# A vision-transformer block on one core: four buffers in the second layer norm, its normalising on ScalarE, tile 0's similarities in halves, two table pieces in each attention step

### What does this kernel compute?

```python
def ref(x, ...):                      # 32 images of 96x96, patches of 16x16: 32 x 36 = 1152 tokens, 256 wide
    h = patches @ W.T + b + pos_embd
    h = h + attention(layernorm(h))   # 16 heads of 64, 4 K/V heads, RMS norm of q and k, window 16, within an image
    h = h + ffn(layernorm(h))         # the second layer norm
    return h

def ffn(x, w_q, bn_gamma, bn_beta, keys, down_embed, up_embed):
    q = x @ w_q                                         # 16 chunks of 128
    q = (q - mean(q)) * rsqrt(var(q) + eps) * gamma + beta   # mean, var over all tokens
    sim = einsum(q, keys)                               # 2 x 8 heads x 64 keys
    sx, ix = top_k(sim[0], 8); sy, iy = top_k(sim[1], 8)
    scores, pk = top_k(all 64 sums sx + sy, 8)
    indices = ...                                       # 8 of 4096 experts for each head
    h = softmax(scores) * gelu_new(x . down_embed[indices])
    return sum over picks of h * up_embed[indices]
```

### What does the change do?

- Table pieces: two in each of the steps 2 to 8 (before: two in steps 2 to 6, three in 7 and 8). The last pair goes behind: its high parts into step 9 on ScalarE, its low parts on VectorE between the last `copy_o` and the last residual.
- Second layer norm: four PSUM banks and four `xnt` buffers in place of two; TensorE transposes tiles three ahead; VectorE takes statistics one tile ahead and forms only `shift = -mean * rstd`; ScalarE writes `xnt = rstd * x + shift`.
- Similarities of tile 0: the first half (512 columns) is computed after `key_constants(2)` and copied at once, the second half stays behind `key_constants(3)`; VectorE takes the first half's maxima ahead of `key_weights_low(3)` and its indices behind `constants_low(1)`. Counts of the semaphores follow.

```diff
--- before.py
+++ after.py
...
-        xnt = sb("xnt", [128, 2, DIM + 1], fp32, p4)
...
+        xnt = sb("xnt", [128, 4, DIM + 1], fp32, p5)
...
+        TOKEN_BANKS = (3, 0, 7, 6)
 
         def table_pieces(step):
-            first = 2 * (step - 2) + (step == NG - 3)
-            count = 0 if step < 2 or step > NG - 3 else 3 if step > NG - 5 else 2
-            return [(n // 2, n % 2) for n in range(first, first + count)]
+            return [(step - 2, 0), (step - 2, 1)] if 1 < step < NG - 2 else []
...
+                if t == 3:
+                    pe.wait_ge(h2_ready, NG)
+                if t > 3:
+                    pe.wait_ge(xn_ready, t - 3)
                 for f in range(FC):
-                    last = nc.tensor.transpose(ps[:, 3 * (1 - t % 2), f * 128:(f + 1) * 128],
+                    last = nc.tensor.transpose(ps[:, TOKEN_BANKS[t % 4], f * 128:(f + 1) * 128],
                                                hT[:, f, t * 128:(t + 1) * 128], ident[:])
...
             attend_group(NG - 1)
+            token_tile(2)
             for t in range(NT):
                 covariance_tile(t)
-                if t + 2 < NT:
-                    token_tile(t + 2)
+                if t + 3 < NT:
+                    token_tile(t + 3)
...
-            for j in range(2, 4):
-                key_weights(j)
-                key_constants(j)
+
+            def similarities_half(t, half, bank):
+
+                cols = slice(half * 512, half * 512 + 512)
+                if t == 0:
+                    pe.wait_ge(keyw_low, 2 * half + 2)
+                for f in range(FC):
+                    for n, (px, pw) in enumerate(((0, 0), (0, 1), (1, 0))):
+                        mm(ps[:, bank, :], xr[:, t % 2, px, f, :], keyw[:, pw, f, cols], start=f == 0 and n == 0, stop=False)
+                if t == 0:
+                    pe.wait_ge(const_low, half + 1)
+                return mm(ps[:, bank, :], minus_one[:], const_row[:, cols], start=False, stop=True)
 
             def similarities(t, bank):
 
                 pe.wait_ge(xr_ready, t + 1)
-                for half in range(2):
-                    cols = slice(half * 512, half * 512 + 512)
-                    if t == 0:
-                        pe.wait_ge(keyw_low, 2 * half + 2)
-                    for f in range(FC):
-                        for n, (px, pw) in enumerate(((0, 0), (0, 1), (1, 0))):
-                            mm(ps[:, bank + half, :], xr[:, t % 2, px, f, :], keyw[:, pw, f, cols], start=f == 0 and n == 0, stop=False)
-                    if t == 0:
-                        pe.wait_ge(const_low, half + 1)
-                    last = mm(ps[:, bank + half, :], minus_one[:], const_row[:, cols], start=False, stop=True)
-                last.then_inc(sim_ready, 1)
-
+                similarities_half(t, 0, bank)
+                similarities_half(t, 1, bank + 1).then_inc(sim_ready, 1)
+
+            key_weights(2)
+            key_constants(2)
+            pe.wait_ge(minus_ready, 1)
+            pe.wait_ge(xr_ready, 1)
+            similarities_half(0, 0, 0).then_inc(sim_ready, 1)
+            key_weights(3)
+            key_constants(3)
...
-            similarities(0, 6)
+            similarities_half(0, 1, 7).then_inc(sim_ready, 1)
             similarities(1, 2)
...
                     copy_weights(6)
                     copy_weights(4)
+                    table_high(WCH - 1, 0)
+                    table_high(WCH - 1, 1)
                     copy_weights(5)
...
+            def normalise_tile(t):
+
+                act.wait_ge(shift_ready, t + 1)
+                if t == 0:
+                    act.wait_ge(ones_ready, 1)
+                if t > 3:
+                    act.wait_ge(xn_back, t - 3)
+                A(xnt[:, t % 4, 0:DIM], ps[:, TOKEN_BANKS[t % 4], 0:DIM], ACT.Identity, bias=shift2[:, t % 2:t % 2 + 1],
+                  scale=rstd2[:, t % 2:t % 2 + 1]).then_inc(xn_ready, 1)
...
             copy_pt(NG - 1)
             copy_o(NG - 1)
+            normalise_tile(0)
+            normalise_tile(1)
             copy_weights(7)
-            for t in range(NT - 1):
-                tokens_high(t)
+            for t in range(2, NT):
+                tokens_high(t - 2)
+                normalise_tile(t)
+            tokens_high(NT - 2)
...
             key_weights_high(2)
+            act.wait_ge(sim_ready, 1)
+            copy_sims_half(0, 0, 0).then_inc(sim_copied, 1)
             key_weights_high(3)
             constants_high(1)
+            act.wait_ge(sim_ready, 2)
+            copy_sims_half(0, 1, 7).then_inc(sim_copied, 1)
...
-            def normalise_tile(t):
+            def shift_tile(t):
 
                 dve.wait_ge(rstd2_ready, t + 1)
-                if t == 0:
-                    dve.wait_ge(ones_ready, 1)
                 if t > 1:
-                    dve.wait_ge(xn_back, t - 1)
-                V.tensor_scalar(xnt[:, t % 2, 0:DIM], ps[:, 3 * (1 - t % 2), 0:DIM], mv2[:, t % 2, 0:1], rstd2[:, t % 2:t % 2 + 1],
-                                ALU.subtract, ALU.mult).then_inc(xn_ready, 1)
+                    dve.wait_ge(xn_ready, t - 1)
+                V.scalar_tensor_tensor(shift2[:, t % 2:t % 2 + 1], mv2[:, t % 2, 0:1], -1.0, rstd2[:, t % 2:t % 2 + 1],
+                                       ALU.mult, ALU.mult).then_inc(shift_ready, 1)
...
-            normalise_tile(0)
-            normalise_tile(1)
+            shift_tile(0)
+            shift_tile(1)
             copy_o(NG - 1)
+            table_low(WCH - 1, 0)
+            table_low(WCH - 1, 1)
             residual(NG - 1)
+            tile_statistics(2)
             for t in range(2, NT):
-                tile_statistics(t)
+                if t + 1 < NT:
+                    tile_statistics(t + 1)
                 tokens_low(t - 2)
-                normalise_tile(t)
+                shift_tile(t)
...
             constants_low(0)
             scale_keys(3)
             key_weights_low(2)
+            top_scores(0, range(FH))
             key_weights_low(3)
             constants_low(1)
-
-            def top_scores(t, cs=range(NC2)):
-
-                dve.wait_ge(sim_copied, t + 1)
-                for c in cs:
-                    last = V.max(best_s[:, c, :], sims(t)[:, c, :])
-                if c == NC2 - 1:
-                    last.then_inc(tops_ready, 1)
-
-            def top_places(t):
-
-                dve.wait_ge(tops_ready, t + 1)
-                if t:
-                    dve.wait_ge(topi_kept, t)
-                for c in range(NC2):
-                    last = V.max_index(best_i[:, c, :], best_s[:, c, :], sims(t)[:, c, :])
-                last.then_inc(topi_ready, 1)
+            top_places(0, range(FH))
...
-            top_scores(0)
-            top_places(0)
+            top_scores(0, range(FH, NC2))
+            top_places(0, range(FH, NC2))
```

More of the change, by code:

```diff
@@ L47 @@
 CHAIN_AT = 182912
+BIAS_AT = 134784
 def vit_block(nc, x_t, tok_w, tok_b, pos, ident_in, bias_in, wq_in, wkv_in, wo_in, qw_in, kw_in,
@@ L150, in vit_block @@
         sb("below", [128, CHAIN_AT - P2_AT], mybir.dt.uint8, p4)
-        xnt = sb("xnt", [128, 2, DIM + 1], fp32, p4)
+        sb("above_bias", [128, 2 * (DIM + 1)], fp32, p4)
         cov = sb("cov", [128, FC, DIM + 1], fp32, p4)
@@ L157, in vit_block @@
         p4.close()
+        p5 = ExitStack()
+        sb("below_bias", [128, BIAS_AT - P2_AT], mybir.dt.uint8, p5)
+        xnt = sb("xnt", [128, 4, DIM + 1], fp32, p5)
+        p5.close()
         p2 = ctx
@@ L165, in vit_block @@
         rstd2 = sb("rstd2", [128, 2], fp32, p2)
+        shift2 = sb("shift2", [128, 2], fp32, p2)
         qsq = sb("qsq", [128, NC2], fp32, p2)
@@ L257, in vit_block @@
         wqt_ready, wqt_copied, wqt_copied_dve = sem("wqt_ready"), sem("wqt_copied"), sem("wqt_copied_dve")
-        ones_ready, token_major, stats_ready, mv_ready = (sem(n) for n in ("ones_ready", "token_major", "stats_ready", "mv_ready"))
+        ones_ready, shift_ready, token_major, stats_ready, mv_ready = (sem(n) for n in ("ones_ready", "shift_ready", "token_major", "stats_ready", "mv_ready"))
         veps_ready, rstd2_ready, xn_ready, xn_back = (sem(n) for n in ("veps_ready", "rstd2_ready", "xn_ready", "xn_back"))
@@ L496, in token_tile @@
                     pe.wait_ge(v_ready, NG)
-                if t > 1:
-                    pe.wait_ge(xn_ready, t - 1)
+                if t == 3:
+                    pe.wait_ge(h2_ready, NG)
+                if t > 3:
+                    pe.wait_ge(xn_ready, t - 3)
                 for f in range(FC):
-                    last = nc.tensor.transpose(ps[:, 3 * (1 - t % 2), f * 128:(f + 1) * 128],
+                    last = nc.tensor.transpose(ps[:, TOKEN_BANKS[t % 4], f * 128:(f + 1) * 128],
                                                hT[:, f, t * 128:(t + 1) * 128], ident[:])
@@ L509, in covariance_tile @@
                 for f in range(FC):
```

(49 more changed lines are left out.)

### Where does the old version spend its time?

The page is one execution under the profiler, slowest core; times in us unless marked ns, Lnnn a source line. Parts: engine busy times, 40 slices in busy tenths (PEclk is TensorE's granted clock), DMA queues, the critical chain, the costliest instruction groups (busy, mean ns, idle before and its releaser), DMA issues.

```text
span 564.4 us, 18239 instructions
## 1 busy us (share of the span) xinstructions
PE 515.3 (91%) x7684; PEld 458.8 (81%) x7684; DVE 440.5 (78%) x1359; ACT 296.8 (53%) x736; POOL 186.9 (33%) x145
## 2 busy tenths in 40 slices
PE   5969899999999989889886697999999999999987
PEld 3948778888888877768675696999999989898987
DVE  1757857888888877565599999989898999997530
ACT  1535977888888866112355434554535454453320
POOL 0032445345554350122202406061524251606050
PEclk9995999999999988999997897999999999999999
DMA  8996000000000010000000000000000000000000
GB/s 293 360 420 225 2 1 2 2 1 2 1 1 2 1 39 1 1 0 2 1 2 3 2 2 3 11 5 8 7 2 14 3 13 2 13 12 5 12 3 20
DMA packets 8314, 21.16 MB, mean 37 GB/s; under 512 B 1341, under 2 KB 6589, under 8 KB 7721
## 3 DMA queue, kind: packets, MB, share of 16 engines
q1 hardware_dynamic: 7224, 18.33, 9.0%
q10 hardware_dynamic: 1008, 1.68, 0.8%
HBM read 18.82 MB, written 1.18 MB: 35 GB/s over the span
## 4 chain that ended last, share of the span: by engine, by line
PE 60%; DVE 23%; issue 7%; ACT 5%; POOL 3%; DMA 1%; SPq 0%; DVEq 0%; POOLq 0%; ACTq 0%
PE ps L658 11%; PE ps L605 8%; PE ps L334 7%; PE ps L396 7%; PE ps L359 5%; DVE act_h L1510 4%; DVE onehot_lo L1485 3%; PE ps L387 3%; DVE best_i L1414 3%; PE ps L642 3%; PE ps L376 2%; PE ps L544 2%; PE ps L414 2%; PE ps L587 2%; PE ps L410 2%
## 5 line engine op out<-in xcount | busy, mean ns | idle before, releaser
L658 PE MATMUL ps<-ah,tables 128*128 128x128 f16 x1152 | 103.9, 221 | 1.0 <-DVE hT L1516 0.7
L605 PE MATMUL ps<-xh,tables 128*128 128x128 f16 x1152 | 100.2, 221 | 2.4 <-ACT act_h L936 2.4
L658 PE MATMUL ps<-al,tables 128*128 128x128 f16 x576 | 99.8, 221 | 0.2 <-issue 0.2
L605 PE MATMUL ps<-xl,tables 128*128 128x128 f16 x576 | 98.7, 221 | 0.0
L605 PEld LDWEIGHTS ps<-xh,tables 128*128 128x128 f16 x1152 | 90.0, 99 | 4.1 <-ACT act_h L936 2.7
L658 PEld LDWEIGHTS ps<-ah,tables 128*128 128x128 f16 x1152 | 90.2, 99 | 2.3 <-issue 1.3
L1660 POOL TENSOR_TENSOR al<-act_h,ah 128x1024 f16<-128x1024 f32 x36 | 75.4, 2126 | 43.1 <-ACT ah L944 43.1
L936 ACT ACTIVATE act_h<-ps,hscale 128x512 f32<-128x512 f32 x72 | 49.2, 687 | 49.7 <-PE ps L605 48.9
L1580 POOL TENSOR_TENSOR rinv<-rmsv,half_neg 108x8 f32<-108x8 f32 (+1 forms) x33 | 48.1, 1480 | 78.2 <-DVE rmsv L1052 78.1
L764 ACT ACTIVATE sm<-sm,nmax 108x108 f32<-108x108 f32 x176 | 65.2, 375 | 15.7 <-DVE nmax L1075 15.7
L1510 DVE SCALAR_TENSOR_TENSOR act_h<-ps,ascale,act_h 128x512 f32<-128x512 f32 x72 | 49.4, 743 | 17.0 <-PE ps L642 17.0
(11 more groups left out here) (174 smaller groups left out, 1011.2 us busy)
## 6 DMA issues: line engine op xcount, KB each, us to landing
tables<-in_down SPq DMA_DIRECT2D x1, 4096.0 KB, 29.1
tables<-in_up SPq DMA_DIRECT2D x1, 4096.0 KB, 36.6
xT<-in_x_t SPq DMA_DIRECT2D x6, 576.0 KB, 11.0
wq<-in_ffn_wq SPq DMA_DIRECT2D x1, 2048.0 KB, 24.3
out<-hT SPq DMA_DIRECT2D x9, 128.0 KB, 2.1
wq<-in_wq ACTq DMA_DIRECT2D x1, 1024.0 KB, 9.9
wo<-in_wo SPq DMA_DIRECT2D x1, 1024.0 KB, 19.2
tokw<-in_tok_w SPq DMA_DIRECT2D x6, 128.0 KB, 9.0
```

Source lines behind the costliest of these rows:

```text
L605: last = mm(ps[:, k % 2, i * 128:(i + 1) * 128], halves[:, k, part * WN + w0:part * WN + w0 + 128], x[:, f, ds(t * 128, 128)], start=f == ...
L658: last = mm(ps[:, 6 + f, 0:128], halves[:, WCH + 1 + c // HG, part * WN + w0:part * WN + w0 + 128], a[:, buf, c, :], start=c == 0 and n == ...
```

### What were the times without the change?

| | |
|---|---|
| median of 3 runs | 566.48 us (565.68 to 567.34) |
| the profiled execution's own time | 566.32 us |
| its span | 564.4 us |
| mean granted TensorE clock | 0.966 |
| busy: TensorE, VectorE, ScalarE, GpSimd | 515.3, 440.5, 296.8, 186.9 us |
| chain that ended last, by engine | PE 60%, DVE 23%, issue 7%, ACT 5%, POOL 3% |
| one table piece | 1.21 us on VectorE (L1204), 1.15 us on ScalarE (L793) |
| one tile of the second layer norm on TensorE | 0.89 us covariance (L510), 0.22 us transpose back (L517), 0.23 us next tile's transpose (L500) |
| one tile of it on VectorE | 0.43 us bn_stats, 0.18 us bn_aggr, 0.16 us variance, 0.38 us `tokens_low`, 0.54 us normalise |
| one tile of it on GpSimd, on ScalarE | 0.55 us rstd, 0.38 us `tokens_high` |
| granted clock, 204.0 to 207.6, 207.6 to 212.0, 212.0 to 216.0, 216.0 to 292.0 us | 1.00, 0.60, 0.59, 1.00 |
| VectorE's 16 maxima and 16 index searches of tile 0 | 2.14 and 3.21 us, from 276.26 us |

### What was predicted before the run?

Chained waits were taken to bound the kernel at the end of attention and in the second layer norm. Table pieces 3.3 us, layer norm 3.0 us and halves 0.3 us sum to 6.6 us, giving 560.0 us, range 557.5 to 563.5.

### What happened to the run time?

New time over old: 0.9891, so faster.

| | before | after |
|---|---|---|
| time, median of 5 runs each | 566.48 us (564.1 to 567.34) | 560.17 us (558.1 to 562.23) |
| ratio, 95% interval | | 0.9891 (0.9851 to 0.993) |
| span of the profiled execution | 564.4 us | 558.4 us |
| mean granted TensorE clock | 0.966 | 0.972 |

What follows compares the result with a forecast made beforehand.

Steps and rivals of the forecast that it cites:

- the wait that swallows the halves: Tile 0's picks: the softmax sum waits for ScalarE's exponentials, so about 3 us saved on VectorE gain only 0.3 us.
- The layer norm's pace: Second layer norm: four buffers overlap the serial work, and TensorE and VectorE set about 1.45 us a tile, from 1.95 us.
- the table term: End of attention: two gaps shrink about 1.3 us each, the clock returns 1.2 us, ScalarE loses 0.5 us; together 3.3 us.
- the clock would hold: Behind the second gap ahead of the scores: with a shorter wait the clock no longer falls to 0.6, returning 1.2 us.
- The layer norm term: Second layer norm: six tiles gain 0.5 us each, 3.0 us in all; the first tiles gain nothing.
- The lead was kept to the end: Stages after tile 0's picks: they keep the 6.6 us, since these picks still set the start of the experts.
- The way to the other side: End of attention and layer norm: ScalarE's added work delays the last P copy and each xh; 568 us, chance of slower 0.03.
- The extra hop: Second layer norm: the added step over shift holds the tile at 1.95 us, part of the case for 568 us.

### Why was the prediction right in the sum, and wrong in its terms?

The forecast was 560.0 us, 6.6 us less, and the measured median is 560.17 us. Three terms made the sum: 3.3 us from the table pieces, 3.0 us from the layer norm, 0.3 us from tile 0's similarities in halves. The traces show 4.5, 1.7 and 0.0 us, 6.2 us in all. The waits of the table pieces and the wait that swallows the halves were the ones named. The layer norm's pace was reasoned wrongly, and the table term was too small. That the sum came out is luck in part: misses of +1.2, -1.3 and -0.3 us nearly cancelled. The time is also no sharp test, as the ratio's interval of 0.9851 to 0.993 allows a gain of 4 to 8 us.

**The main cause is the placement of the table pieces.** Three pieces in steps 7 and 8 of attention made ScalarE wait for VectorE's low part ahead of the copies of Q and K. With two pieces in each of the steps 2 to 8, the last pair put into step 9, and nothing else changed, the kernel took 560.6 us beside 564.95 us of the kernel before (ratio 0.9908, interval 0.9865 to 0.9952), and from the output product of step 6 on, attention ended 4.51 us earlier, the same as the 4.50 us of the whole change.

**The table term was 3.3 us and measured 4.5 us.** It was added up from 1.3 us for each of the two gaps ahead of the scores, 1.2 us for the clock, less 0.5 us for two pieces put ahead of the last copy of P. The first gap shrank by 1.3 us, as forecast. The second shrank by 1.9 us instead of 1.3 us, because the forecast took the 2.7 us of an ordinary step as what stays, and step 9, which has no projections, comes down from 4.0 us to 2.11 us. With the low clock gone, the stretch from the start of step 9's scores to the end of its output product shrank by 2.0 us instead of 1.2 us: the forecast counted the scores alone (4.28 us for 2.71 us), but four weight transposes behind them (1.11 us for 0.66 us) and the P transposes (2.87 us for 1.69 us) lay in the same stretch at 0.60; of these 3.2 us, 2.0 us reached the chain, and TensorE waits for other engines twice there now (0.78 and 1.04 us). Against this, the two pieces ahead of the last copy of P gave back 1.1 us instead of 0.5 us: the eight transposes that this copy needs end at 218.36 us and it starts at 219.44 us, and the lead of 5.3 us ahead of that copy is 4.3 us behind it. The 0.3 us that are left are small differences in step 8 (0.1 us) and behind that copy (0.2 us).

**That the clock would hold was right, and its cause was tested.** Before the change TensorE stood idle for 2.22 us ahead of step 9's scores, and the granted clock was 0.60 behind it, which lies between its two levels, 2.4 GHz (1.00) and 1.2 GHz (0.50); with the table pieces placed anew and 0.31 us of idle time it stayed at 1.00. With the 512 KB load of the keys taken out of that stretch in the kernel before (DMA share 0.01 instead of 0.44) the scores still took 4.37 us at a clock of 0.64. The length of one idle time doesn't settle the clock, though: ahead of the similarities of tile 2 TensorE stood idle for 1.78 us in every kernel measured here, and the six products behind it took 1.66 us at a clock of 1.00 in six of the eight, but 1.84 and 2.74 us in the other two, where the clock fell to about 0.6. The Trainium skill, in "TensorE: Matmul & The Clock Gate", Part 1, says that a gate passes all pulses or half of them by how busy TensorE has recently been; by that rule the load could not matter, and the trace agrees with its 4.37 us.

**The layer norm term was too large: 1.7 us, not 3.0 us.** The forecast took the pace from the busiest engine, about 1.45 us a tile. The measured pace is 1.75 us, and no engine is full at it (TensorE was busy 84% of the time from 229 to 241 us). It is set by a ring through the orders of two engines: TensorE puts the transpose of tile t+3 behind the covariance product of tile t, and VectorE puts the statistics of tile t+1 ahead of shift(t). So shift(t), ScalarE's normalise, the covariance and two transposes, the statistics of tile t+3, the low part and shift(t+2) follow each other: 0.10 + 0.62 + 1.14 + 0.22 + 0.23 + 0.78 + 0.41 us, the first of them the shift, make 3.50 us for two tiles. With the low part and the shift put ahead of the statistics on VectorE, and nothing else changed, the pace fell to 1.56 us a tile and the layer norm ended 1.14 us earlier. What binds there is again a ring and not a full engine: shift(t), statistics (0.83 us), rstd on GpSimd (0.54 us), shift(t+1). So the step that failed is the forecast that the busiest engine sets the pace. The normalise is a link of the ring on ScalarE as it would be on VectorE, and moving it made it hardly longer: it takes 0.565 us there and took 0.544 us on VectorE. The Trainium skill, in "ScalarE: Activation LUTs", section "Table sets: the hidden batching unit", says that cheap functions such as identity are in every table set; the trace agrees, as no table load stands between the last exponentials and the nine normalises.

**The halves brought nothing, where 0.3 us were forecast.** The reason given, that the softmax sum waits for ScalarE's exponentials behind the copies of tiles 1 and 2, was right: VectorE's maxima and indices ended 2.7 us earlier, counted from the query moments (the first products behind the layer norm), and the lead turned into 2.95 us of idle time ahead of that sum. With the halves undone the wait is 0 and the kernel takes 560.44 us (ratio 0.9919, interval 0.9893 to 0.9946), and the one-hot comes 48.23 us behind the query moments against 48.38 us. With the halves the sum even comes 0.4 us later (38.97 us behind the query moments for 38.57 us); TensorE starts the last key weights 1.1 us later there, behind the first half, and ends the similarities of tile 1 0.4 us later. Whether the first half on TensorE or VectorE's maxima ahead of the last low key weights cost this was not tried apart. That the waits hid a real gain is shown by moving the exponentials, the picks' transpose and their copy forward: then the one-hot came 45.70 us behind the query moments with the halves and 48.24 us without. Whether such 2.5 us reach the end of the kernel stays open: the ratios of those two kernels were 0.9896 and 0.9894, with intervals of about 0.3% to each side.

**The lead was kept to the end, as forecast.** It was 6.2 us at the start of tile 0's one-hots and 6.3 us at the end. The reason given, that tile 0's picks set the start of the experts, fits the kernel with the picks moved forward: its one-hot came 2.7 us earlier than in the changed kernel and its first gating 2.6 us earlier.

**The way to the other side did not come.** ScalarE did delay the last copy of P, by 1.1 us, but not tile by tile in the layer norm, where its own work, 0.57 and 0.38 us a tile, lies below the pace of 1.75 us. The extra hop did not hold the tile at 1.95 us either.

### What carries over to other kernels?

When several buffers take a serial loop apart, don't read the new pace from the busiest engine: follow one tile's result through each engine's program order until it comes back, and divide by the tiles that lie between. A piece of spare work is free only where its engine is not awaited next; if the wait that it causes leaves TensorE idle, the clock may fall, and then all the products in that stretch pay, not only the first. An earlier result gains nothing until the next engine on its path is ready to take it: ask where the consumer's other input comes from.

### What did the runs show of the hardware?

- The clock fell behind an idle time of 2.22 us ahead of the scores (0.60 in the 4.4 us that followed, the scores 4.28 us), and not behind 1.31 us of idle time in the step before it (1.00 from 187 to 200 us, the scores 2.71 us).
- The same 1.78 us of idle time ahead of tile 2's similarities left the clock at 1.00 in the profiled executions of the kernel before, of the changed kernel and of the one with the halves undone. In those of the kernel with the table pieces alone and of the one with the halves and the picks moved forward it was 0.60 from 279 to 283 us and 0.57 from 272 to 276 us. What decides between the two is open.
- Part of the spread between runs of one kernel goes with the clock. With the table pieces alone, the three runs with a mean granted clock of 0.979 to 0.982 took 556.4 to 558.53 us, and the five with 0.963 to 0.967 took 561.15 to 564.11 us. Medians of ten such runs don't settle differences of 1 or 2 us between kernels; the landmarks within one trace of each show more, but of single executions.
